# Four groups of edits to an attention block: first high parts, first maxima, z passes, last output

### What is the reference?

```python
x_n = _group_norm(x, gn_w, gn_b)             # 32 groups of 8 channels
q = _conv1x1(x_n, wq, bq)
k = _conv1x1(x_n, wk, bk)
v = _conv1x1(x_n, wv, bv)
# to_heads: 4 heads of 64 channels, 1024 positions
attn = jnp.einsum('bhqd,bhkd->bhqk', q, k) * scale
attn = jax.nn.softmax(attn, axis=-1)
out = jnp.einsum('bhqk,bhkd->bhqd', attn, v)
out = _conv1x1(out, wp, bp)
return x + out
```

### What does the change do?

Four groups of edits. (1) Start: the variance's eviction adds epsilon, the factor's steps are fewer, z_hi comes from raw x by ScalarE while VectorE makes the float32 z in y32, the weights' low parts stand between the z passes; the high parts of the first two k and q jobs are evicted from PSUM by ScalarE; the first unit's maxima are issued two per three matmuls. (2) In the slots z is made in place in slots 10 and 11 (z_full) and rounded to z_hi in slots 13 and 14. (3) The last image's residual x is loaded in slot 17 and the output bias added to it by GpSimd. (4) The TAIL slots are gone: the last p_lo is VectorE's, the last "o" and "y" are done in quarters of 256 columns, filler matmuls stand between, and VectorE evicts "y" together with the addition of x. Cut to its core:

```diff
+    LAST_IMAGE = {31: ("y", 0, 0, 0)}
-    MAX_AFTER = ((), (), ((0, 0), (0, 1)), ((0, 2), (0, 3)), ((0, 4), (0, 5)), ((0, 6), (0, 7)))
+    MAX_MIDWAY = ((), (), (), (2, 3), (6, 7), (MXJ - 1,))
+    MAX_AFTER = ((), (), (0, 1), (4, 5), (), ())
+    TAIL_WARM = (3, 5)
@@ lo_on_dve
-            return G % 2 == 0
+            return G % 2 == 0 or G == TOTAL - 1
@@ sync: slot, and after the slots
-                if g == 27 and b < B:
+                if g == (17 if b == B - 1 else 27):
                     wait(sp, s_yx, 4 * b)
                     sp.dma_start(xres[:, :, :], x_v[b]).then_inc(s_xres, 16)
+            for i in range(CT):
+                sp.wait_ge(s_last_y, i + 1)
+                sp.dma_start(out_v[B - 1, :, i, halves(0)], y32[:, i, halves(0)]).then_inc(s_out, 16)
+            for n in range(2):
+                for i in range(CT):
+                    sp.wait_ge(s_last_y, CT * (n + 1) + i + 1)
+                    sp.dma_start(out_v[B - 1, :, i, quarters(n)], y32[:, i, quarters(n)]).then_inc(s_out, 16)
@@ tensor: job, slot, after the slots
+                        if n == 2:
+                            for m in midway:
+                                if m < MXJ - 1:
+                                    first_maximum(0, m)
+                                else:
+                                    shift_transpose(0)
-                if early and old is not None:
+                if done is not None and old is not None:
                     weigh(old)
+            def keep_clock(n):
+                for _ in range(TAIL_WARM[n]):
+                    nc.tensor.matmul(st[0][:, 0:512], w_hi["p"][:, 0, 0:P], z_hi[:, 0, 0:512], start=True, stop=True)
+            def tail_transposes(n, bank):
...
+                for q in range(2):
+                    last = nc.tensor.transpose(bank[:, q * P:(q + 1) * P], o32[:, 1, 2 * n + q, :], ident[:, :])
+            for G in range(TOTAL - LAG, TOTAL - 1):
+                weigh(G)
+            job("y", 1, 0, B - 1, mxb[0])
+            weigh(TOTAL - 1)
+            keep_clock(0)
+            bank_empty()
+            for n, bank in enumerate((gen, mxb[1])):
+                tail_transposes(n, bank)
+            keep_clock(1)
+            for n in range(2):
+                for i in range(CT):
+                    tail_y(n, i)
@@ scalar
+                        nc.scalar.activation(kq_hi[kind][:, halves(j)], bank[:, :], ACT.Identity,
+                                             bias=bias_s[kind][:, i:i + 1], scale=QKV_SCALE / (Z_SCALE * W_SCALE))\
+                          .then_inc(s_first_hi[kind], 1)
-                    nc.scalar.activation(gvar[:, :], bank[:, 0:CT], ACT.Copy).then_inc(s_gvar, 1)
+                    nc.scalar.activation(veps[:, :], bank[:, 0:CT], ACT.Identity, bias=eps[:, 0:1])\
+                      .then_inc(s_gvar, 1)
+                if g in (10, 11) and b + 1 < B:
+                    z_full(b + 1, g - 10)
                 if g in (13, 14) and b + 1 < B:
                     z_high(b + 1, g - 13)
+            def z_full(b, t):
+                wait(act, s_za, b + 1)
+                nc.scalar.activation(xin[:, t, :], xin[:, t, :], ACT.Identity, bias=z_b[:, t:t + 1],
+                                     scale=z_a[:, t:t + 1]).then_inc(s_zfull, 1)
             def z_high(b, t):
-                wait(act, s_za, b + 1)
-                for dst in (z_hi, xin):
-                    last = nc.scalar.activation(dst[:, t, :], xin[:, t, :], ACT.Identity, bias=z_b[:, t:t + 1],
-                                                scale=z_a[:, t:t + 1])
-                last.then_inc(s_zhi, 1)
+                wait(act, s_zfull, CT * (b - 1) + t + 1)
+                nc.scalar.activation(z_hi[:, t, :], xin[:, t, :], ACT.Copy).then_inc(s_zhi, 1)
+            def first_z_high(j):
+                act.wait_ge(s_za, 1)
+                for t in range(CT):
+                    nc.scalar.activation(z_hi[:, t, halves(j)], xin[:, t, halves(j)], ACT.Identity,
+                                         bias=z_b[:, t:t + 1], scale=z_a[:, t:t + 1]).then_inc(s_z0_hi, 1)
@@ vector
+            def finish(n, i, bank, where):
...
+                nc.vector.scalar_tensor_tensor(out=y32[:, i, where], in0=bank[:, 0:cols],
+                                               scalar=1.0 / (O_SCALE * W_SCALE), in1=xres[:, i, where],
+                                               op0=ALU.mult, op1=ALU.add).then_inc(s_last_y, 1)
             first_z(0)
+            split_weights(0)
+            first_z_low(0)
             split_weights(1)
             first_z(1)
-            first_z_low(0)
             first_z_low(1)
             split_weights(2)
             split_weights(3)
-            low_kq(dve, "k", 0, 0, 0)
...
-            for j in range(2):
+            for j in range(4):
                 row_max(1, j)
             low("v", 0, 0, 0)
+            normalise(B * UNITS - 2)
+            p_low(TOTAL - 1)
+            finish(0, 0, gen, halves(0))
+            normalise(B * UNITS - 1)
+            finish(1, 1, mxb[0], halves(0))
+            for n, bank in enumerate((gen, mxb[1])):
+                tail_low(n, bank)
+            for n in range(2):
+                for i in range(CT):
+                    finish(CT * (n + 1) + i, i, tail_banks[CT * n + i], quarters(n))
@@ gpsimd
-            first_rstd(0)
-            high("q", 0, 0, 0)
-            high("k", 0, 0, 0)
-            high("k", 0, 1, 0)
-            wait(pool, s_lo["k"], 1)
+            power(0).then_inc(s_rstd, 1)
+            low_kq(pool, "k", 0, 0, 0)
             low_kq(pool, "k", 0, 1, 0)
             low_kq(pool, "q", 0, 0, 0)
-            high("q", 0, 1, 0)
             low_kq(pool, "q", 0, 1, 0)
+                if b == B - 1 and g in (21, 23):
+                    add_bias((g - 21) // 2)
```

More of the change, by code:

```diff
@@ L165, in attention_block @@
         s_za = sem("s_za")
+        s_zfull = sem("s_zfull")
+        s_rstd = sem("s_rstd")
         s_zhi = sem("s_zhi")
         s_zlo = [sem(f"s_zlo{t}") for t in range(CT)]
-        s_rstd = sem("s_rstd")
         s_z0_32 = sem("s_z0_32")
@@ L174, in attention_block @@
         s_e32 = {n: sem(f"s_e32_{n}") for n in "kq"}
+        s_first_hi = {n: sem(f"s_first_hi_{n}") for n in "kq"}
         s_hi = {n: sem(f"s_hi_{n}") for n in "kqvo"}
@@ L196, in attention_block @@
         s_ones = sem("s_ones")
+        s_xb = sem("s_xb")
+        s_last_full = sem("s_last_full")
+        s_last_y = sem("s_last_y")
+        s_tail_o = sem("s_tail_o")
+        s_tail_hi = sem("s_tail_hi")
+        s_tail_lo = sem("s_tail_lo")
         block = ctx.enter_context(nc.Block())
@@ L209, in job_at @@
             b, g = place(G)
-            table = TAIL_JOBS if b == B else {**JOBS, **FIRST_IMAGE} if b == 0 else JOBS
-            if G < 0 or g not in table:
+            table = {**JOBS, **(FIRST_IMAGE if b == 0 else LAST_IMAGE if b == B - 1 else {})}
+            if not 0 <= G < TOTAL or g not in table:
                 return None
@@ L246, in lo_on_dve, with wait_hi, is_last, quarters @@
         def lo_on_dve(G):
-            return G % 2 == 0
+            return G % 2 == 0 or G == TOTAL - 1
         def wait_p_lo(eng, G):
-            wait(eng, s_plo_dve if lo_on_dve(G) else s_plo_pool, G // 2 + 1)
+            wait(eng, s_plo_dve if lo_on_dve(G) else s_plo_pool, G // 2 + 1 + (G == TOTAL - 1))
+        def wait_hi(eng, kind, count):
+            if count <= 2:
+                wait(eng, s_first_hi[kind], count)
+            else:
+                wait(eng, s_hi[kind], count - 2)
+        def is_last(todo):
+            return todo is not None and todo[0] == "y" and todo[3] == B - 1
+        def quarters(n):
+            return slice(HALF + n * 2 * P, HALF + (n + 1) * 2 * P)
         def halves(j):
@@ L286, in low_kq @@
         def low_kq(eng, kind, i, j, b):
-            wait(eng, s_hi[kind], nth(i, j, b) + 1)
+            wait(eng, s_e32[kind], nth(i, j, b) + 1)
+            wait_hi(eng, kind, nth(i, j, b) + 1)
             eng.tensor_tensor(kq_lo[kind][:, halves(j)], e32[kind][:, j, :], kq_hi[kind][:, halves(j)],
@@ L304, in dup @@
             def dup(n, p, b, h, signal):
-                wait(sp, (s_lo if n == "k" else s_hi)[n], nth(p, 1, b) + 1)
+                if n == "k":
+                    wait(sp, s_lo[n], nth(p, 1, b) + 1)
+                else:
+                    wait_hi(sp, n, nth(p, 1, b) + 1)
                 top, second = (k_both, kq_lo[n]) if n == "k" else (q_twice, kq_hi[n])
@@ L336, in slot @@
                     shift_to_row(U)
-                if g == 2 and b < B:
+                if g == 2:
                     dup_all("k", 1, b)
-                if g == 4 and b < B:
+                if g == 4:
                     dup_all("q", 1, b)
-                if b > 0 and g == (5 if b < B else 3):
+                if b > 0 and g == 5:
                     store(b - 1, 0)
-                if b > 0 and g == (11 if b < B else 7):
+                if b > 0 and g == 11:
```

(149 more changed lines are left out.)

10 lines of the change are left out of this document (3 added, 7 removed).

### What did one profiled run look like?

One profiled execution on the slowest core, in us unless ns is written; L12 is line 12 of the kernel. 1 busy time (PEld: TensorE's weight loads), 2 busy tenths in 40 slices (PEclk: granted clock), 3 DMA queues, 4 the chain that ended last, 5 costly groups with the idle time before them and its releaser, 6 DMA issues.

```text
span 413.3 us, 11152 instructions
## 1 busy us (share of the span) xinstructions
PE 378.1 (91%) x4653; PEld 234.8 (57%) x4653; DVE 313.4 (76%) x536; ACT 313.4 (76%) x366; POOL 232.1 (56%) x195
## 2 busy tenths in 40 slices
PE   2789899899999999799999999799999999999884
PEld 1524476456665567456665657456665656655661
DVE  4776979678877987767878987757887687998552
ACT  1526787987878777988787787978778787888851
POOL 5144754776277665677476666478455744344440
PEclk9998999999999999999999999989999999999997
DMA  6054500034300611034320621003320351000301
GB/s 204 0 117 140 135 22 2 18 112 96 113 26 2 156 52 52 2 103 104 71 84 2 141 67 52 2 2 79 78 103 2 72 136 52 2 2 2 105 34 69
DMA packets 14409, 26.97 MB, mean 65 GB/s; under 512 B 2444, under 2 KB 4248, under 8 KB 14360
## 3 DMA queue, kind: packets, MB, share of 16 engines
q1 hardware_dynamic: 14336, 26.26, 22.9%
q10 hardware_dynamic: 24, 0.01, 0.0%
HBM read 9.44 MB, written 4.19 MB: 33 GB/s over the span
## 4 chain that ended last, share of the span: by engine, by line
PE 71%; DVE 15%; ACT 5%; issue 5%; DVEq 1%; POOLq 1%; POOL 1%
PE gen L417 17%; PE st L487 11%; PE st L488 10%; PE mx L465 10%; PE pv L505 6%; PE pv L508 6%; PE pv L507 6%; DVE mx L681 5%; DVE p_lo L711 4%; PE st L417 2%; ACT st L631 2%; DVEq L676 1%; DVE shift_row L693 1%; PE gen L451 1%; PE mx L472 1%
## 5 line engine op out<-in xcount | busy, mean ns | idle before, releaser
L863 POOL TENSOR_TENSOR p_lo<-p,p_hi 128x1024 f16<-128x1024 f32 x64 | 136.2, 2128 | 101.4 <-ACT p L631 101.4
L681 DVE TENSOR_REDUCE mx<-mx 128x1 f32<-128x512 f32 x256 | 171.3, 685 | 22.3 <-PE mx L465 19.6
L628 ACT ACTIVATE p_hi<-st 128x1024 f16<-128x1024 f32 x128 | 131.0, 1024 | 64.6 <-PE st L488 63.1
L505 PE MATMUL pv<-v_hi,p_hi 128*128 128x65 f16 x1024 | 106.1, 194 | 2.1 <-DVE o L718 1.8
L507 PE MATMUL pv<-v_lo,p_hi 128*128 128x64 f16 x1024 | 106.2, 193 | 0.0
L508 PE MATMUL pv<-v_hi,p_lo 128*128 128x65 f16 x1024 | 106.2, 194 | 0.0
L487 PE MATMUL st<-q_twice,k_both 128*128 128x512 f16 x256 | 97.6, 381 | 6.3 <-DVE p_lo L711 6.3
L505 PEld LDWEIGHTS pv<-v_hi,p_hi 128*128 128x128 f16 x1024 | 94.6, 98 | 12.0 <-issue 4.0
L507 PEld LDWEIGHTS pv<-v_lo,p_hi 128*128 128x128 f16 x1024 | 93.9, 98 | 13.2
L488 PE MATMUL st<-q_max,k_one 65*128 65x512 f16 x256 | 97.7, 382 | 0.0
L508 PEld LDWEIGHTS pv<-v_hi,p_lo 128*128 128x128 f16 x1024 | 94.0, 98 | 0.0
(11 more groups left out here) (140 smaller groups left out, 491.6 us busy)
## 6 DMA issues: line engine op xcount, KB each, us to landing
xres<-in_x_dram SPq DMA_DIRECT2D x4, 1024.0 KB, 5.0
out_dram<-y SPq DMA_DIRECT2D x16, 256.0 KB, 2.2
q_twice<-st_hi_q SPq DMA_DIRECT2D x28, 128.0 KB, 2.3
xin<-in_x_dram SPq DMA_DIRECT2D x6, 512.0 KB, 3.3
k_both<-st_hi_k SPq DMA_DIRECT2D x16, 128.0 KB, 2.3
k_one<-st_hi_k SPq DMA_DIRECT2D x16, 128.0 KB, 2.4
k_both<-st_lo_k SPq DMA_DIRECT2D x16, 128.0 KB, 2.3
q_max<-st_lo_q SPq DMA_DIRECT2D x14, 128.0 KB, 2.4
```

The costliest lines, as they stand in the source:

```text
L505: nc.tensor.matmul(pv_v[:, q, :], hi, vh, start=k == 0 and q == 0, stop=False, skip_group_check=True)
L628: nc.scalar.activation(p_hi[:, G % PR, :, :], scores, ACT.Exp, scale=SM_SCALE / M_SCALE)
L681: nc.vector.reduce_max(mx8[:, U % 2, tile, part:part + 1], mxb[(MXJ * U + j) % 2][:, :], AX.X)\
L863: nc.gpsimd.tensor_tensor(p_lo[:, G % PR, :, :], p_full(G), p_hi[:, G % PR, :, :], ALU.subtract)\
```

### How long did it take before?

| | before |
|---|---|
| median of 3 runs | 413.24 us (413.13 to 413.28) |
| the profiled execution | 414.99 us, its span 413.3 us, mean granted clock 0.986 |
| PE busy | 378.1 us (91%) |
| DVE, ACT busy | 313.4 us (76%) each |
| POOL busy | 232.1 us (56%) |

### What did the forecast say?

TensorE was taken as busy nearly without a gap outside start, z passes and tail, with nothing changing there. 413.2 - 4.0 - 4.2 - 3.6 = 401.4 us, range 398.5 to 405.0.

### What happened to the run time?

New time over old: 0.9719, so faster.

The kernel after takes 401.74 us (401.39 to 402.25, 4 runs) against 413.26 us for the kernel before on the same chip: a ratio of 0.9719, 95% interval 0.9702 to 0.9736, so 11.5 us less. On a second chip the same kernel took 401.87 us and the ratio was 0.9685 (0.9655 to 0.9716).

The account below looks back on a forecast made before the run.

Parts of the forecast that it names:

- 4.0 us at the start: Before the first exponential: shorter factor chain, maxima without waits, high parts straight from PSUM; 4.0 us less in all.
- 4.2 in the z passes: Middle: one ScalarE z pass per slot over four slots halves the burst; 1.4 us three times, 4.2 us less.
- 3.6 at the end: Tail: quarter matmuls behind fillers, no ScalarE eviction of y, smaller last addition and store; together 3.6 us less.
- its own warning: Middle: granted clock at its lower level for 30 us, costing about 15 us, ending at 416 us; slower given 0.02.
- The first projection: Start: TensorE's first projection 1.4 us earlier, with a GpSimd addition and a VectorE step off the factors' chain.
- the shorter waits and the high parts straight from PSUM: Start: three matmuls per pair of maxima remove VectorE's gaps, about 1.9 us; no GpSimd cast, about 0.7.
- its three stretches: Start, middle around the z passes, and tail: the whole gain of about 12 us was to come from these.
- busy nearly without a gap: TensorE between the start, the z passes and the tail: nearly no idle time, so nothing there changes.
- the 2.6 forecast: Tail: the last output's quarter matmuls behind filler matmuls need about 2.6 us in all, 1.8 less.

### Why the time was right and three of its steps were not

The kernel was forecast at 401.4 us and took 401.74. Three terms had been named: 4.0 us at the start, 4.2 in the z passes, 3.6 at the end. In the traces of the two kernels the edits gave 2.6, 3.6 and 1.6 us, and a fourth part of 2.4 us had not been named, nor had 2.8 us that came back because TensorE's granted clock fell less often. The time was right by luck: forgotten gains stood in for two overrated ones. (These parts, with 0.6 us by which the input was ready earlier, come to more than the 11.5 us between the medians, since the profiled execution of the kernel before was 1.7 us above its median.)

**The main cause** is ScalarE's z passes no longer standing in one burst. This edit alone, made in the kernel before, took it from 415.29 to 408.64 us; taken out of the kernel after, it cost 4.9 us (401.87 to 406.73), of the 12.5 us by which that kernel was faster than the one before beside it. It works twice. ScalarE was busy for 4.00 of 4.00 us while TensorE had 2.40 us of work in them, a stall of 1.1 to 1.6 us per image; and behind such a stretch the granted clock fell in some executions to its lower level for about 3 us, which cost 1.3 us each time. The prediction sized the stall (1.4 us per image, three images) well and left the clock out; its own warning was of the opposite sign, that denser work would make the clock fall. The kernel after holds 0.999 to 1.0 on average, the kernel before 0.982 to 0.990, and the latter's executions at 0.990 were among its fastest, those at 0.982 its slowest.

**The start** had the right steps, but they were oversized: 4.0 us had been summed, 2.6 came. It is best measured from the matmul of the first image's group variances. No edit stands ahead of it, yet its own start varied from 9.3 to 10.4 us among the kernels that have the new start. From it to the first exponential the kernel before took 24.83 us and the kernel after 20.71. The first projection came 1.25 us closer (1.4 was said); from there to the last of the eight maxima 1.79 us were saved, where the shorter waits and the high parts straight from PSUM had been put at 2.6; about 0.5 was given back behind them. The rest, 1.5 us, is clock, which was not foreseen: the first v projection took 2.7 us before, with a mean granted clock of 0.69 in the 5 us around it, and 1.5 us at full clock after. In the kernel before TensorE had waited 1.45 us for the last maxima just ahead of it. That is not a sure gain: in the kernel with the old start and only the weighting moved this projection also ran at full clock, and its first exponential stood 23.28 us behind the variances. The whole kernels agree: with the edits ahead of slot 0 alone the time was 411.19 against 415.29 us, but 2.2 to 3.0 us less in executions of like mean clock.

**The forgotten edit** was the weighting with v, which now always stands ahead of the second of a slot's two row maxima; the diff has it, though none of the four groups names it. The prediction said that nothing changes between its three stretches. But the second maximum waited 15 times for VectorE to read the transposed maxima out of the bank, 8.5 us in the weight loads' waits and 2.7 in the matmuls' own; with only this edit made it waited once, and the kernel took 410.80 against 415.29 us, 2.7 to 3.5 us less at like mean clocks. Laid over each other slot by slot, the two traces move apart there in steps of 0.33 us, 2.4 us in the kernel after. The step that failed was reading "busy nearly without a gap" as "nothing to gain": gaps of a third of a microsecond, a few in each image, do not show in tenths of a slice.

**The tail** was overrated: 3.6 us were forecast, 1.6 came. Behind the last weighting it did what was said, 3.3 us (8.96 to 5.64 us up to the last VectorE result, 2.63 us for the quarter matmuls against the 2.6 forecast, at full clock). But 1.7 us were lost ahead of it, which the prediction did not look at. One line gives the last p_lo to VectorE, and the same predicate decides what the last scores wait for: they now waited 1.02 us for GpSimd's p_lo of slot 125, which does not read their bank. With that wait taken out the kernel took 400.42 instead of 401.87 us. The rest comes with the output projection placed in slot 127. In the kernel before it stood between the weightings of slots 123 and 124 and filled most of TensorE's wait for the normalisation of the last unit but one:

```profile
397.49 0.19 PE L505 MATMUL pv<-v_hi,p_hi 128*128 128x65 f16 x1 [0.35 <-DVE o L718]
```

In the kernel after, these two weightings follow each other directly, and that wait shows as 0.87 us instead of 0.35.

What stays open: the z passes alone gave 1.6 us per image without the clock, but 1.1 to 1.2 in company of the other edits. No run had the edits of the tail alone, so their 1.6 us rest on the two traces and on the runs without the fillers and without the extra wait. The medians of the single edits (z passes, weighting, start) sum to 15.2 us, more than the whole. Their intervals are 2.4 to 3.1 us wide each and the kernel before itself scatters with the clock, so this sum cannot be used; at like mean clocks the same three come to 9 to 12 us.

### What carries over to other kernels?

A burst on an engine that is not the busiest can stall the busiest one and then cost once more through its clock: spread it over the slots that have idle time. Judge the result by several executions, and compare those of like mean granted clock: the start's edits looked like 4.1 us by medians and were 2.2 to 3.0. When an operation moves to another engine, look for every predicate that named its old place; a shared one can change a wait far from the edit. In a kernel whose TensorE is 91% busy, look at each repeated wait by its count, since fifteen small ones were worth about as much as one visible stage.

### What did the runs show of the hardware?

The granted clock fell behind a stretch without any long pause. In the kernel before TensorE's longest gap at the third image's z passes was 1.09 us, and the same gaps, to 0.01 us, stood at the first image's, where the clock stayed at 1.0:

```profile
77.19 0.38 PE L487 MATMUL st<-q_twice,k_both 128*128 128x512 f16 x1 [1.09 <-DVE p_lo L711]
...
266.21 0.38 PE L487 MATMUL st<-q_twice,k_both 128*128 128x512 f16 x1 [1.09 <-DVE p_lo L711]
```

With only the weighting moved it fell at the second image instead, with only the start's edits at the second and the third. So whether a given burst costs 1.3 us more is not settled by the schedule alone. In the traces of the four kernels with the burst the clock fell at 5 of 12 groups of z passes; in those of the five kernels with the passes spread, where TensorE's longest gap there was 0.66 us, at none of 15. The Trainium skill, "TensorE: Matmul & The Clock Gate", Part 1, says that a monitor sets the clock "based on how busy the PE has been recently", with two states only, and that the point of change varies from run to run; this case's trace agrees, with score matmuls 0.22 us or 0.43 us apart and nothing lasting in between.

A z pass on ScalarE became shorter on the way: scale and bias from per-partition columns took 1.24 us, the plain copy that now makes z_hi 1.06 (with both columns z_hi took 1.24 too in the kernel before), as two lines of the timeline of the kernel after show.

```profile
61.66 1.24 ACT L725 ACTIVATE xin<-xin,z_b,z_a 128x1024 f32<-128x1024 f32 x1
...
67.30 1.06 ACT L730 ACTIVATE z_hi<-xin 128x1024 f16<-128x1024 f32 x1
```

The Trainium skill, "ScalarE: Activation LUTs", What ACT_TABLE_LOAD costs, puts about 93 ns on each such column operand; the two here measure 0.18 us together, which agrees.
